# Two groups of TensorE transposes done by the DVE and through DRAM instead, and separate down-weight buffers for steps 2 and 3

**Profiler page.** How to read it: one execution, slowest core, us unless ns; L and a number is a source line. 1 busy time by engine, 2 the same in 40 slices (tenths; PEclk the granted TensorE clock), 3 DMA queues, 4 the chain that set the end, 5 groups by cost and what they waited for, 6 DMA issues and landing times.

```text
span 251.5 us, 3878 instructions
## 1 busy us (share of the span) xinstructions
PE 243.9 (97%) x1175; PEld 201.4 (80%) x1175; DVE 180.1 (72%) x357; ACT 137.4 (55%) x275; POOL 130.8 (52%) x120
## 2 busy tenths in 40 slices
PE   8899999999999999999999999999999999999992
PEld 3687888977788888888888888888888888888792
DVE  3898979787898677586666559976666565666676
ACT  3585761746365564485545545555555555545432
POOL 1822241347567555547556447656574747565522
PEclk9999999999999999999999999999999999999997
DMA  7999910075000000003620000110000000000002
GB/s 224 356 430 426 416 68 3 19 198 127 0 4 0 0 3 0 0 0 108 187 53 0 1 3 0 43 42 0 0 0 0 0 0 0 0 0 0 0 3 83
DMA packets 8405, 17.58 MB, mean 70 GB/s; under 512 B 2504, under 2 KB 5192, under 8 KB 7624
## 3 DMA queue, kind: packets, MB, share of 16 engines
q1 hardware_dynamic: 7816, 16.76, 19.4%
q10 hardware_dynamic: 576, 0.66, 0.8%
HBM read 16.23 MB, written 1.18 MB: 69 GB/s over the span
## 4 chain that ended last, share of the span: by engine, by line
PE 89%; DVE 3%; ACT 2%; DMA 2%; issue 1%; POOL 1%; DVEq 0%; ACTq 0%
PE psum L449 52%; PE psum L438 32%; DMA w_att<-in_w_qkvo 2%; PE psum L464 2%; PE psum L638 1%; DVE glu L1283 1%; POOL guL L369 1%; DVE kv L1115 1%; PE psum L647 1%; ACT turned L825 0%; ACT y_sb L774 0%; PE psum L628 0%; PE psum L657 0%; DVE wo_split L1104 0%; ACT wo_split L791 0%
## 5 line engine op out<-in xcount | busy, mean ns | idle before, releaser
L369 POOL TENSOR_TENSOR guL<-w_raw,guH 128x512 fp32r<-128x512 f32 x48 | 65.5, 1365 | 81.0 <-ACT guH L838 81.0
L449 PE MATMUL psum<-zH,guH 128*128 128x512 f32 x192 | 75.2, 392 | 0.0
L449 PE MATMUL psum<-zH,guL 128*128 128x512 f32 x192 | 74.8, 389 | 0.0
L438 PE MATMUL psum<-split 128*128 128x512 f32 x270 | 69.0, 391 | 0.4 <-POOL split L373 0.3
L1259 DVE TENSOR_TENSOR split<-glu,split 128x512 fp32r<-128x512 f32 x45 | 46.0, 1023 | 24.0 <-ACT split L864 23.9
L438 PEld LDWEIGHTS psum<-split 128*128 128x128 f32 x270 | 50.4, 188 | 11.5 <-POOL split L373 0.7
L449 PE MATMUL psum<-zL,guH 128*128 128x512 f32 x192 | 59.2, 389 | 0.0
L373 POOL TENSOR_TENSOR split<-w_raw,split 128x256 fp32r<-128x256 f32 x47 | 50.2, 1068 | 11.2 <-ACT split L843 11.2
L838 ACT CAST guH<-w_raw 128x512 fp32r<-128x512 f32 (+1 forms) x48 | 29.8, 621 | 27.1 <-PE psum L449 27.1
L449 PEld LDWEIGHTS psum<-zH,guH 128*128 128x128 f32 x192 | 36.1, 188 | 7.8 <-issue 0.5
L449 PEld LDWEIGHTS psum<-zL,guH 128*128 128x128 f32 x192 | 36.0, 188 | 7.6
(11 more groups left out here) (143 smaller groups left out, 223.2 us busy)
## 6 DMA issues: line engine op xcount, KB each, us to landing
w_raw<-in_ffn_w SPq DMA_DIRECT2D x6, 1536.0 KB, 16.0
turned<-comb_rows SPq DMA_DIRECT2D x12, 128.0 KB, 3.1
kv<-comb_rows SPq DMA_DIRECT2D x12, 128.0 KB, 3.1
w_att<-in_w_qkvo SPq DMA_DIRECT2D x3, 256.0 KB, 5.0
x_sb<-in_x SPq DMA_DIRECT2D x3, 256.0 KB, 4.8
out<-att SPq DMA_DIRECT2D x6, 128.0 KB, 1.8
turned<-comb_rows SPq DMA_DIRECT2D x8, 64.0 KB, 2.2
kv<-comb_rows SPq DMA_DIRECT2D x8, 64.0 KB, 2.2
```

Source lines behind the costliest of these rows:

```text
L369: nc.gpsimd.tensor_tensor(guL[:, j, :], w_raw[:, c, 0:GU], guH[:, j, :], ALU.subtract).then_inc(guL_ready, 1)
L438: return nc.tensor.matmul(dst, lhs, rhs, start=start, stop=stop)
L449: mm = nc.tensor.matmul(dst, a, right[second], start=start and n == 0, stop=stop and n == last)
```

**Timings so far.**

| what | value |
|---|---|
| time, median of 3 runs | 252.95 us (252.11 to 253.0) |
| the profiled execution | 253.27 us, its span 251.5 us |
| PE busy | 243.9 us (97%) |
| DVE busy | 180.1 us (72%) |
| ACT busy | 137.4 us (55%) |
| POOL busy | 130.8 us (52%) |
| chain of waits, share of PE | 89% |
| granted TensorE clock | 0.995 of full speed |

**Computes.**

```python
def reference(x, Wq, bq, Wk, bk, Wv, bv, Wo, bo, gate_w, gate_proj, up_proj, down_proj):
    # x is (2, 512, 256); 16 heads of 16; 32 experts of width 96, 8 chosen per token
    x = x + _layernorm(_attn(_layernorm(x)))      # linear attention, relu on Q and K, decay exp(-pos / n)
    h = _layernorm(x).reshape(-1, 256)
    probs = softmax(h @ gate_w.T)
    top_w, top_i = top_k(probs, 8)
    top_w = top_w / sum(top_w)
    comb = zeros((t, 32)).at[arange(t)[:, None], top_i].add(top_w)
    g = einsum('th,ehi->eti', h, gate_proj)
    u = einsum('th,ehi->eti', h, up_proj)
    o = einsum('eti,eih->eth', silu(g) * u, down_proj)
    y = einsum('eth,te->th', o, comb)
    return x + _layernorm(y)
```

**Change tried.** The turn of batch 1's input and the turn of batch 0's sums no longer use PE. The DVE transposes 32x32 blocks (input_turns after steps 9 and 10; second_sums and first_sums in step 24), and SP moves the blocks to their places by writing them to DRAM in runs of 32 floats and reading them back (turn_input: 16 stores and a load; turn_sums: 8 stores and a load). ACT and the DVE take the high and low parts of the input from SBUF in step 14, the logits of batch 1 move from step 12 to step 15, and the sums are normed two steps later than before. Steps 2 and 3 get the buffer of the output weights (wo_split) for their down weights, so ACT and POOL split them before step 4's gate and up weights. On the DVE, the low part of the output weights comes before the low part of batch 1's first half, and the low part of step 0's glu before the routing weights of step 1.

```diff
--- before.py
+++ after.py
@@ -137,6 +137,12 @@
         root_rows, roots = (att[:, 1, n:n + 2].rearrange("p a c -> p (a c)").rearrange("p (t c) -> p t c", t=TILES)
                             for n in (0, 2))
         KV = slice(D_MODEL, QKV)
+        spare = kv[:, :].rearrange("p b t m c -> p (b t m c)")
+        input_blocks = spare[:, 0:TILES * D_MODEL].rearrange("p (t c) -> p t c", t=TILES)
+        input_turned = spare[:, TILES * D_MODEL:2 * TILES * D_MODEL].rearrange("p (k t) -> p k t", k=KD)
+        sum_blocks = turned[:, 1, 0]
+        turned_rows = nc.dram_tensor("turned_rows", (D_MODEL, TOKENS), F32, kind="Internal").ap()
+        sum_rows = nc.dram_tensor("sum_rows", (TOKENS, D_MODEL), F32, kind="Internal").ap()
         lastH, lastL = guH[:, 0, 0:D_MODEL], guL[:, 0, 0:D_MODEL]
         early_glu = [y_sb[:, 0, n:n + 2].rearrange("p t c -> p (t c)") for n in (0, 2)]
         last_gluH, last_gluL = zH[:, 0, 0, :], zL[:, 0, 0, :]
@@ -163,7 +169,7 @@
         BANK_LOGITS = (3, 7)
         BANK_TURNED_Y = 4
         ATT_BANKS = ((0, 1, 2, 3), (7, 7, 6, 6))
-        MOE_BANKS = ((6, 6, 7, 7), (6, 7, 4, 5))
+        ROW_BANKS = (6, 7, 4, 5)
 
         WIDE = (True, False)
 
@@ -184,7 +190,7 @@
         def last_in_bank(banks, b, t):
             return t == TILES - 1 or banks[b][t + 1] != banks[b][t]
 
-        FIRST = 16
+        FIRST = 18
         WARM_START, WARM_STEP = 7, 2
 
         x_first = [sem(f"x_first{t}") for t in range(2)]
...
@@ -285,14 +297,18 @@
 
             return early_glu[j] if isinstance(s, int) and s in EARLY else glu[:, j, :]
 
+        def dn_of(part, j, s):
+
+            if isinstance(s, int) and s in EARLY:
+                return wo_split[:, part, j, :]
+            return (dnH, dnL)[part][:, j, :]
+
         def rows(buf, b):
             return [buf[:, b, t, :] for t in range(TILES)]
 
-        def moe_rows(b):
-
-            two = len(set(MOE_BANKS[b])) < TILES
-            return [bank(n)[:, (t % 2) * D_MODEL:(t % 2 + 1) * D_MODEL] if two else bank(n)[:, 0:D_MODEL]
-                    for t, n in enumerate(MOE_BANKS[b])]
+        def last_rows_of():
+
+            return [bank(n)[:, 0:D_MODEL] for n in ROW_BANKS]
 
         def shifts(n):
 
@@ -334,6 +350,28 @@
                     sp.dma_start(weight_tiles[b][32 * q:32 * (q + 1), groups, :],
                                  rows[q, groups].partition_broadcast(32)).then_inc(weights_in[b][n], 16)
 
+            def turn_input():
+
+                for t in range(TILES):
+                    sp.wait_ge(input_blocked, t + 1)
+                    for a in range(4):
+                        sp.dma_start(turned_rows.rearrange("(c j) (u a i) -> u a j c i", j=32, u=TILES, a=4)[t, a],
+                                     input_blocks[32 * a:32 * (a + 1), t, :].rearrange("p (c i) -> p c i", i=32)
+                                     ).then_inc(input_stored, 16)
+                sp.wait_ge(input_stored, 16 * 4 * TILES)
+                sp.dma_start(input_turned, turned_rows.rearrange("(k p) t -> p k t", p=P)).then_inc(input_in, 16)
+
+            def turn_sums():
+
+                for k, blocked in ((1, outT_second), (0, sums_blocked)):
+                    sp.wait_ge(blocked, 1)
+                    for q in range(4):
+                        sp.dma_start(sum_rows.rearrange("(u j) (k q i) -> k q j u i", j=32, k=KD, q=4)[k, q],
+                                     sum_blocks[32 * q:32 * (q + 1), k, :].rearrange("p (u i) -> p u i", i=32)
+                                     ).then_inc(sums_stored, 16)
+                sp.wait_ge(sums_stored, 16 * 4 * KD)
+                sp.dma_start(moe[:, 0], sum_rows.rearrange("(t p) d -> p t d", p=P)).then_inc(sums_in, 16)
+
             for b in range(BATCHES):
                 sp.wait_ge(turned_ready, b + 1)
                 store(b)
@@ -341,6 +379,9 @@
                 for n in range(len(ROUNDS) - 2):
                     spread(b, n)
                 spread(b, len(ROUNDS) - 2)
+                if b == 0:
+                    turn_input()
+            turn_sums()
 
             for b in range(BATCHES):
                 rows = out[b].rearrange("(t p) d -> p t d", p=P)
@@ -370,7 +411,7 @@
 
             def low_dn(c, j, s):
                 pool.wait_ge(dnH_ready, s + 1)
-                nc.gpsimd.tensor_tensor(dnL[:, j, :], w_raw[:, c, GU:W_CHUNK], dnH[:, j, :],
+                nc.gpsimd.tensor_tensor(dn_of(1, j, s), w_raw[:, c, GU:W_CHUNK], dn_of(0, j, s),
                                         ALU.subtract).then_inc(dnL_ready, 1)
 
             def step(j, s, gu=None, dn=None):
@@ -402,11 +443,11 @@
             low_gu(2, 0, 2)
             low_gu(3, 1, 3)
             low_dn(1, 1, 1)
+            low_dn(2, 0, 2)
+            low_dn(3, 1, 3)
             low_gu(4, 0, 4)
             low_gu(5, 1, 5)
-            low_dn(2, 0, 2)
             low_gu(6, 0, 6)
-            low_dn(3, 1, 3)
             low_dn(4, 0, 4)
             inverse_root(LN_ATT1)
             low_dn(5, 1, 5)
@@ -421,10 +462,11 @@
             step(0, CHUNKS - 2, 0, CHUNKS - 1)
             step(1, CHUNKS - 1, 1, 0)
             s0 = CHUNKS
-            step(0, s0, 2, 1)
-            step(1, s0 + 1, 3, 2)
+            for c in range(5):
+                step(c % 2, s0 + c, c + 2, c + 1)
             inverse_root(LN_MOE[0])
-            with pool.Fori(2, CHUNKS - 3, 2) as c:
+            step(1, s0 + 5, 7, 6)
+            with pool.Fori(6, CHUNKS - 3, 2) as c:
                 for j in range(2):
                     step(j, c + (s0 + j), c + (2 + j), c + (1 + j))
             pool.wait_ge(dnH_ready, STEPS)
@@ -609,15 +651,15 @@
                 pe.wait_ge(dnL_ready, s + 1)
                 pe.wait_ge(gluH_ready, s + 1)
                 for m in range(KD):
-                    for n, part in enumerate((dnH, dnL)):
-                        product(bank(BANK_Y + m), part[:, j, m * P:(m + 1) * P], gluH[:, j, :], start and n == 0, False)
+                    for n in range(2):
+                        product(bank(BANK_Y + m), dn_of(n, j, s)[:, m * P:(m + 1) * P], gluH[:, j, :], start and n == 0, False)
                 pe.wait_ge(gluL_ready, s + 1)
                 for m in range(KD):
-                    mm = product(bank(BANK_Y + m), dnH[:, j, m * P:(m + 1) * P], gluL[:, j, :], False, stop)
+                    mm = product(bank(BANK_Y + m), dn_of(0, j, s)[:, m * P:(m + 1) * P], gluL[:, j, :], False, stop)
                 mm.then_inc(down_psum, 1)
 
             def row_bank(t):
-                return bank(MOE_BANKS[1][t])[:, 0:D_MODEL]
+                return bank(ROW_BANKS[t])[:, 0:D_MODEL]
 
             def turn_sums():
 
@@ -647,17 +689,6 @@
                         mm = nc.tensor.matmul(row_bank(t), g[:, c], d, start=False, stop=d is lastH and g is last_gluL,
                                               skip_group_check=True)
                     mm.then_inc(moe_psum, 1)
-
-            def turn_back(b):
-
-                for k in range(KD):
-                    pe.wait_ge((outT_first, outT_second)[k], b + 1)
-                    for t in range(TILES):
-                        c = t * D_MODEL % 512 if MOE_BANKS[b].count(MOE_BANKS[b][t]) > 1 else 0
-                        mm = nc.tensor.transpose(bank(MOE_BANKS[b][t])[:, c + k * P:c + (k + 1) * P],
-                                                 outT[:, b, k, t * P:(t + 1) * P], ident)
-                        if k == KD - 1 and last_in_bank(MOE_BANKS, b, t):
-                            mm.then_inc(moe_psum, 1)
 
             def warm(count):
 
@@ -708,20 +739,11 @@
             down(0, 2)
             down(1, 3)
 
-            def turn_input():
-                pe.wait_ge(att_biased, 2 * TILES)
-                turn(y_sb, 1, 6, [(z_front, 4), (z_front, 5), (z_back, 2), (z_back, 3)], zT_psum)
-
-            beside = {
-                9: turn_input,
-            }
             for s in range(5, FIRST):
                 gate_up(0, s % 2, s, first_product if s == 5 else None)
-                if s == 12:
+                if s == 15:
                     route(1)
                 down((s - 1) % 2, s - 1)
-                if s in beside:
-                    beside[s]()
             with pe.Fori(FIRST, CHUNKS - 5, 2) as s:
                 for j in range(2):
                     gate_up(0, j, s + j)
@@ -734,7 +756,8 @@
             gate_up(1, 0, s0)
             down(1, s0 - 1, stop=True)
             gate_up(1, 1, s0 + 1)
-            turn_back(0)
+            pe.wait_ge(outT_first, 1)
+            pe.wait_ge(outT_second, 1)
             down(0, s0, start=True)
             with pe.Fori(2, CHUNKS - 5, 2) as c:
                 for j in range(2):
@@ -838,9 +861,11 @@
                 nc.scalar.copy(guH[:, j, :], w_raw[:, c, 0:GU]).then_inc(guH_ready, 1)
 
             def split_dn(c, j, s):
-                if not (isinstance(s, int) and s < 2):
-                    act.wait_ge(down_psum, s - 1)
```

(104 more changed lines are left out.)

**Effect.** New time over old: 0.9937, so faster.

| what | before | after |
|---|---|---|
| time, median (22 executions each) | 252.48 us | 250.66 us (249.78 to 252.74) |
| ratio to before | | 0.9937, 95% interval 0.9919 to 0.9955 |
| the profiled execution, its span | 253.27, 251.5 us | 250.79, 249.1 us |
| PE busy | 243.9 us | 241.6 us |
| DVE busy | 180.1 us | 179.5 us |

The changed kernel is 1.8 us faster, and its own times are wider: 14 executions lie between 249.8 and 251.0 us (median 250.3), 8 between 251.8 and 252.7 us. Six of those eight have a mean granted TensorE clock of 0.990 to 0.992, where the 14 have 0.996 to 1.000. The kernel before has long executions too, but far fewer: 3 of 59 over all comparisons here (254.93, 254.22 and 254.78 us). So most of the eight are the changed kernel's own, and the experiments look for their cause.

The account below looks back on a forecast made before the run. TensorE (PE) was taken to bound the kernel, busy 243.9 of 251.5 us. From 252.95 us, 1.6 for transposes plus 0.9 for holes came off, 0.3 went back for tight places: 250.75, said as 250.7 us, range 249.6 to 252.4.

Parts of the forecast that it names:

- a group of 8 transposes: On PE at 85.29 (y_sb) and 151.91 us (turned): removing each group wins 0.79 us, 1.6 us for both.
- The three holes in front: PE's waits at 23.17 (0.35 us), 56.90 (about 0.4) and 63.40 (0.26): closing them wins 0.9 of 1.0 us.
- two tight places: Low input just as PE comes to the logits, and sums needed by step 27: together 0.3 us taken off the gain.
- 3 us or so to spare before step 14: Batch 1's input through DRAM, loads about 3.1 us each, would land some 3 us before step 14 needs it.
- The strongest way to be slower: DMA queueing makes the sums 3 to 4 us late; DVE and PE stand at step 27: about 254.3 us; slower 0.10.

**Why the prediction was right, and where its terms were off.**

The forecast was 250.7 us, 2.2 us below before; the kernel took 250.66 us, 1.8 below the 252.48 of before in the same comparison. The main cause of the gain is the front, PE's three small holes before step 5: with the two changes of order on the DVE and the own down weights of steps 2 and 3 alone the kernel took 251.16 us, 1.34 us less than before. The turn of the sums off TensorE adds 0.60 us in the medians (250.56 us with the input turned by TensorE as before), and 0.8 us in the traces, from step 4 to the down products of step 24. The turn of the input adds nothing: where the sums stayed on TensorE, the kernel took 251.32 us, and in the traces it costs 0.2 us. It frees PE for 0.79 us and gives it back at a hole of 0.88 us before the logits of batch 1.

- **PE bounds the kernel, and a group of 8 transposes is worth 0.79 us of it.** Right: both groups are gone from PE's timeline. For the sums all of it arrived in the traces (94.74 us for that stretch with the front alone, 93.94 with the sums off TensorE too). For the input nothing did (94.93).
- **The three holes in front were counted as 0.9 us.** The mechanism was right for all three, the size was low: 1.34 us arrived in the run of the front alone. In the profile the first gave 0.46 us where the idle column said 0.35, the second 0.49 where 0.4 was counted, and the third, for the down weights of steps 2 and 3, 0.51 where the column said 0.26. A product's record is 0.39 us long where the spacing is 0.23, so the column leaves out 0.16 us of a hole.
- **0.3 us was taken off for two tight places, the low input before the logits and the sums in step 27.** The first was the right place and much too small: PE stood still for 0.88 us, and the stretch from step 5 to step 24 won only 0.55 us where two groups of 0.79 us were taken off. With the logits one step later the kernel took 249.61 us, 1.05 us less in the median; 0.14 us of that can be due to steps 18 and 19, which this kernel also has written out instead of in a loop. What the sum missed is that the turned input lies in SBUF: the first subtraction took 1.23 us beside POOL's work, against 0.68 us where the same subtraction reads PSUM, in the same step and beside the same POOL instruction. The second place was safe for PE: the DVE waited 0.60 us for the sums, PE not at all.
- **The input was given 3 us or so to spare before step 14.** Its load was issued at 96.66 us and took 3.4 us to land, and ACT read it at 101.97: 1.9 us to spare, enough.
- **What the sum didn't have: the clock.** In 8 of 22 executions the kernel took 251.8 to 252.7 us, six of them at a mean clock of 0.990 to 0.992. In a profiled long execution of a kernel with the same hole one step later the granted clock fell to half behind the hole, during the last of the logits' small products, and six down products took 2.71 us instead of 1.36. A late landing was ruled out by giving the data 4 us more (two of six still long, 252.08 and 252.85 us). The sums were ruled out by turning them on TensorE again (two of six still long, 252.89 and 253.13 us); with the input on TensorE none of six was long. With a hole of 1.6 us six of twelve were long, and the trace shows the same fall. Without the hole, with the logits in step 16, none of nine was. So the hole is a condition; why one execution falls and the next doesn't, no run shows. The Trainium skill, page "TensorE: Matmul & The Clock Gate", section "What's actually happening", says that the window in which the gate's monitor watches TensorE is free-running and doesn't reset when a kernel starts. By that the outcome would depend on where the hole falls in it, which no run here tests. Whether the small products behind the hole are needed for the fall wasn't tested either. Two of the eight long executions (252.31 and 252.74 us at 0.998 and 0.997) don't show the low clock; their cause stays open. The kernel before has such executions as well, 3 of 59, one of them at 0.993 and one at 0.999.
- **The strongest way to be slower, 4096 pieces for each turn queueing at the DMA engines, the sums 3 to 4 us late and 254.3 us.** It didn't come. The eight stores of the sums were issued from 148.59, their load at 156.22, and the sums were read at 160.11, just in step 27.

So the number came out near in part by luck. Two errors went opposite ways: the front gave about 0.45 us more than counted, and the input's turn cost 0.2 us where 0.79 less the 0.3 taken off, 0.5 us, was counted for it. And the forecast started from 252.95 us, the median of three executions; from the 252.48 us of the comparison the same terms would have given 250.3 us.

**What to carry to other kernels.**

Work moved off the bounding engine is worth its time only if the new producer is ready when the bounding engine comes. Work out the other engine's last step before that point, and where the operands lie: here the same step, read from SBUF instead of PSUM, came 0.55 us later, and waiting one step more with the consumer was worth 1.05 us. Read holes of a pipelined TensorE from start to start, less the spacing, not from the idle column. And a hole that costs 0.9 us by itself cost about 2 us more in a third of the executions here, most of them with the clock fallen behind it; look at the spread of the times and at each execution's mean clock before the median is explained.

**What the runs showed of the hardware that was not expected.**

- After a hole of 0.9 us and 1.8 us of 64-column products the granted TensorE clock fell from 2.4 to 1.2 GHz in a part of the executions: long ones, most with a low mean clock, were 8 of 22, 2 of 6, 2 of 6 and 2 of 6 with a hole of about 0.9 us, 6 of 12 with one of 1.6 us, 0 of 26 in the changed kernels with no hole there or one of 0.3 us, and 3 of 59 in the kernel before. The fall itself was seen in two traces.
- A DVE subtraction of 128x512 with both operands in SBUF took 1.23 us beside a POOL instruction, 0.68 us right after it with POOL at rest, and 0.68 us beside the same POOL instruction with one operand in PSUM.
- Stores in runs of 128 bytes did not hold PE up: the input's 16 stores took 1.7 us each in the median from issue to landing, the last of them was issued at 93.7 us and the load that waits for all at 96.66. The sums took 11.5 us from the first store, at 148.59, to being read.
